# Layer 1 attention: keys and queries normalised straight from PSUM

**Profiler page.** The page is one execution under the profiler, slowest core; times in us unless marked ns, Lnnn a source line. Parts: engine busy times, 40 slices in busy tenths (PEclk is TensorE's granted clock), DMA queues, the critical chain, the costliest instruction groups (busy, mean ns, idle before and its releaser), DMA issues.

```text
span 426.3 us, 6682 instructions; the slowest of 8 cores (420.0 to 426.3 us)
## 1 busy us (share of the span) xinstructions
PE 340.7 (80%) x2274; PEld 296.1 (69%) x2274; DVE 323.2 (76%) x768; ACT 241.0 (57%) x459; POOL 192.5 (45%) x215
## 2 busy tenths in 40 slices
PE   0848795996998999984699996679999999763497
PEld 0726685986997888883599996457877778642375
DVE  2789898689588977664689998978698788824763
ACT  1432657675677867763266531665787676532353
POOL 2598577265546321022204543055557557613124
PEclk9965798998899999999599999599999999977579
DMA  7800201200013001002414455035422442304300
GB/s 198 279 27 19 81 12 48 91 2 0 2 31 119 2 1 51 0 2 98 128 71 162 161 151 153 0 98 150 144 63 92 149 153 80 118 0 175 118 2 7
DMA packets 8866, 34.51 MB, mean 81 GB/s; under 512 B 1472, under 2 KB 2048, under 8 KB 7424
## 3 DMA queue, kind: packets, MB, share of 16 engines
q1 hardware_dynamic: 8832, 34.08, 25.0%
HBM read 33.95 MB, written 0.07 MB: 80 GB/s over the span
## 4 chain that ended last, share of the span: by engine, by line
PE 36%; DVE 33%; issue 13%; DMA 5%; ACT 5%; POOL 5%; SPq 2%; DVEq 0%; ACTq 0%; POOLq 0%
PE PS L184 8%; PE PS L185 7%; PE PS L186 7%; DMA W_raw<-in_w_groups 4%; PE PS L552 3%; PE PS L670 3%; PE PS L682 3%; DVE KN L1549 3%; DVE PT_lo L1300 2%; DVE QT_hi L1499 2%; POOL rr L1804 2%; DVE KN L1277 2%; DVE MX L1376 2%; DVE W_lo L1431 2%; DVE V L1192 2%
## 5 line engine op out<-in xcount | busy, mean ns | idle before, releaser
L909 ACT ACTIVATE prob<-PS,NM,RQ 128x640 f32<-128x640 f32 (+1 forms) x32 | 30.0, 937 | 11.1 <-DVE NM L1379 11.0
L1879 POOL TENSOR_TENSOR W_lo<-W_raw,W_hi 128x1024 fp32r<-128x1024 f32 x8 | 21.4, 2675 | 31.6 <-ACT W_hi L959 31.6
L895 ACT ACTIVATE prob<-prob,RC 128x640 f32<-128x640 f32 (+1 forms) x32 | 28.2, 882 | 13.1 <-DVE RC L1295 13.0
L1804 POOL TENSOR_TENSOR rr<-vv,vec 128x2 f32<-128x2 f32 (+1 forms) x44 | 33.9, 771 | 3.5
L1549 DVE TENSOR_SCALAR KN<-KN,mv,rr 128x128 f32<-128x128 f32 (+1 forms) x64 | 31.6, 542 | 3.7 <-POOL rr L1804 3.4
L1300 DVE TENSOR_TENSOR PT_lo<-PS,PT_hi 128x640 fp32r<-128x640 f32 (+1 forms) x32 | 28.4, 886 | 7.0 <-ACT PT_hi L889 6.9
L1376 DVE TENSOR_REDUCE MX<-PS 128x1 f32<-128x640 f32 (+1 forms) x32 | 28.2, 882 | 5.6 <-PE PS L543 5.5
L552 PE MATMUL PS<-ident,prob 128*128 128x128 f32 x176 | 25.7, 283 | 7.0 <-DVE PT_lo L1300 7.0
L184 PE MATMUL PS<-PT_hi,V_hi 128*128 128x256 f32 x96 | 29.9, 312 | 1.4 <-DVE PT_lo L1300 1.3
L184 PE MATMUL PS<-W_hi,ctx_hi 128*128 128x256 f32 x96 | 29.3, 305 | 1.5 <-DVE ctx_lo L1332 1.5
L184 PE MATMUL PS<-W_hi,QT_hi 128*128 128x256 f32 (+2 forms) x96 | 29.5, 307 | 1.2 <-DVE QT_lo L1501 0.8
(11 more groups left out here) (272 smaller groups left out, 1227.0 us busy)
## 6 DMA issues: line engine op xcount, KB each, us to landing
W_raw<-in_w_experts SPq DMA_DIRECT2D x8, 1024.0 KB, 6.5
W_raw<-in_w_groups SPq DMA_DIRECT2D x14, 512.0 KB, 7.0
W_raw<-in_w_groups SPq DMA_DIRECT2D x8, 768.0 KB, 5.9
W_raw<-in_w_groups SPq DMA_DIRECT2D x3, 1024.0 KB, 6.7
W_raw<-in_w_experts SPq DMA_DIRECT2D x5, 608.0 KB, 5.1
W_raw<-in_w_groups SPq DMA_DIRECT2D x8, 256.0 KB, 6.7
XS<-in_w_experts SPq DMA_DIRECT2D x2, 608.0 KB, 4.3
V<-in_w_experts SPq DMA_DIRECT2D x1, 608.0 KB, 3.9
```

What stands on the lines that cost most here:

```text
L895: nc.scalar.activation(p, p, ACT.Copy, scale=RC[:, u % 4, 0:1]).then_inc(L0["pnorm"], 1)
L909: nc.scalar.activation(probs[t][:, 0:w], PS[:, base:base + w], ACT.Exp, bias=NM[:, u % 4, 0:1], scale=RQ[:, col:col + 1], accum_out=SM[:, ...
L1804: nc.gpsimd.tensor_tensor(root, vv[0:rows_, n % 2, 0:blocks], minus_half[0:rows_, :].broadcast_to([rows_, blocks]), ALU.pow).then_inc(L["r ...
L1879: nc.gpsimd.tensor_tensor(W.lo[:, at:at + EDN], W_raw[:, raw:raw + EDN], f32(W.hi[:, at:at + EDN]), ALU.subtract).then_inc(M0["dn_lo"], 1)
```

**Starting point.**

| what | value |
|---|---|
| median of 3 runs | 427.69 us (427.16 to 428.77) |
| the profiled execution's own time | 428.12 us |
| its span, slowest core | 426.3 us (cores 420.0 to 426.3) |
| TensorE matmul busy | 340.7 us (80%) |
| DVE busy | 323.2 us (76%) |
| ScalarE busy | 241.0 us (57%) |
| GpSimd busy | 192.5 us (45%) |
| chain that ended last | PE 36%, DVE 33%, issue 13%, DMA 5%, ACT 5%, POOL 5% |

**Computes.**

```
def _ln(x, w, b):
    mu = jnp.mean(x, axis=-1, keepdims=True)
    var = jnp.mean(jnp.square(x - mu), axis=-1, keepdims=True)
    return (x - mu) * jax.lax.rsqrt(var + EPS) * w + b
...
q  = _ln(q,  qln_w,  qln_b);   k  = _ln(k,  kln_w,  kln_b)      # per head, d = 128
qx = _ln(qx, qxln_w, qxln_b);  kx = _ln(kx, kxln_w, kxln_b)
core = _gqa(q, k, v)           # softmax(q k / sqrt(d)) v over the tokens
xout = _gqa(qx, kx, vx)        # the same over the 512 context rows
cat = jnp.concatenate([core, xout], axis=-1)
catq = _div_clamp_fp8(cat, proj_smooth)
return jnp.einsum('bsi,oi->bso', catq, wproj) * (proj_in_scale * proj_w_scale)
```

**Patch.** Keys and queries are no longer copied to SBUF: front1 and back1 read the bank. ScalarE copies only the values. A projection waits for the normalisation of the batch two before it, whose bank it takes over, instead of for its copy. On DVE the normalisation of batch 1 moves ahead of the statistics of batch 2.

```diff
-        def raw1_batch(k):
-            flat = (KN[:, 1, 0:256], KN[:, 1, 256:512], KN[0:OWN, 1, 512:1024], SQ[:, 0:256])[k]
-            return flat.rearrange("p (n d) -> p n d", d=P)
+        def projected1(k):
+            if k == 2:
+                return bank(2, rows=OWN).rearrange("p (n d) -> p n d", d=P)
+            return bank(2 + k % 2).rearrange("p (n d) -> p n d", n=2)[:, :, 0:P]
...
             def project1(i, k):
                 n, w0 = 4 * i + k, group_raw(i)
                 if n >= 2:
-                    pe.wait_ge(L1["raw"], n - 1)
+                    pe.wait_ge(L1["norm"], n - 1)
...
-            def raw1(i, k):
-                n = 4 * i + k
-                act.wait_ge(L1["proj"], n + 1)
-                if i >= 1:
-                    act.wait_ge(L1["norm"], n - 3)
-                if k == 2:
-                    nc.scalar.activation(raw1_batch(k), bank(2, rows=OWN).rearrange("p (n d) -> p n d", d=P), ACT.Copy)\
-                        .then_inc(L1["raw"], 1)
-                    return
+            def v_out1(i, k):
+                act.wait_ge(L1["proj"], 4 * i + k + 1)
                 if i >= 3:
                     act.wait_ge(L1["outt"], i - 2)
-                both, v0 = bank(2 + n % 2).rearrange("p (n d) -> p n d", n=2), (0, 2, None, CT)[k]
-                nc.scalar.activation(raw1_batch(k), both[:, :, 0:P], ACT.Copy)
-                nc.scalar.activation(V1[:, i % 3, v0:v0 + 2, :], both[:, :, P:256], ACT.Copy).then_inc(L1["raw"], 1)
+                v0 = (0, 2, None, CT)[k]
+                nc.scalar.activation(V1[:, i % 3, v0:v0 + 2, :],
+                                     bank(2 + k % 2).rearrange("p (n d) -> p n d", n=2)[:, :, P:256], ACT.Copy)\
+                    .then_inc(L1["v_out"], 1)
...
             def front1(i, k):
-                raw = raw1_batch(k)
+                raw = projected1(k)
                 if n >= 1:
                     dve.wait_ge(L1["aggr"], n)
-                dve.wait_ge(L1["raw"], n + 1)
+                if k == 2:
+                    dve.wait_ge(L1["proj"], n + 1)
+                else:
+                    dve.wait_ge(L1["v_out"], 3 * i + (1, 2, None, 3)[k])
...
             def back1(i, k):
-                raw = raw1_batch(k)
+                raw = projected1(k)
...
+                if new and i >= 0:
+                    back1(i + 1, 1)
                 if new:
                     front1(i + 1, 2)
                 if i == -1:
                     c_lo(1)
-                if new and i >= 0:
-                    back1(i + 1, 1)
                 if new:
                     front1(i + 1, 3)
                     back1(i + 1, 2)
```

More of the change, by code:

```diff
@@ L77 @@
               "v_hi roped rope_sum norm t_hi rowmax nmax rsum pt_lo o_lo x_done w_lo wo_lo var rstd v_lo t_lo").split()
-ATTN1_SEMS = ("proj raw sums aggr var rstd norm turned t_vec c_hi c_lo wo_hi wo_lo scores nmax prob rsum "
+ATTN1_SEMS = ("proj v_out sums aggr var rstd norm turned t_vec c_hi c_lo wo_hi wo_lo scores nmax prob rsum "
               "pnorm pt pt_out outt o_mul o_bf o_exp o_magic o_add o_q y x_scaled k_scaled x_done").split()
@@ L1082, in _ @@
                 if new:
-                    raw1(i + 1, 0)
+                    v_out1(i + 1, 0)
                 if now:
@@ L1089, in _ @@
                 if new:
-                    raw1(i + 1, 1)
+                    v_out1(i + 1, 1)
                 if i == -1:
@@ L1100, in _ @@
                     exp1(i)
-                if new:
-                    raw1(i + 1, 2)
                 if now:
@@ L1107, in _ @@
                 if new:
-                    raw1(i + 1, 3)
+                    v_out1(i + 1, 3)
                 if i + 3 < GROUPS1:
```

**After the run.** The edit cost 6.6% of the run time.

The changed kernel takes 455.46 us (median of 4 runs, 454.72 to 457.73) against 427.82 us before: a ratio of 1.0662, 95% interval 1.063 to 1.0693, so 27.6 us slower.

What follows compares the result with a forecast made beforehand. Nearly full, in-order TensorE in layer 1's attention was taken as the bound: 2.4 us late less 0.45 us gained is 1.9 us per group, over seven groups 13.3 us, giving 441 us, range 433 to 448.

Steps and rivals of the forecast that it cites:

- Its direction: Whole kernel: slower, with chance 0.89, against 0.06 for within 0.5% and 0.05 for faster.
- its first wait: Layer 1's attention: the token projection waits for the second context half's normalisation, behind GpSimd's root, and starts 2.4 us late.
- 0.45 us per group: First keys' normalisation, read from PSUM, was expected shorter; TensorE's wait of some 0.45 us for it would go in each group.
- the wait of the next group's first projection: That projection now also needs the queries' norm, expected at about the same moment, near 342.75; no added time was given.
- TensorE is nearly full and works in order: Layer 1's attention: TensorE busy 12.56 of 13 us, so a wait before one of its steps mostly lengthens the group.
- Moving batch 1's normalisation ahead of the queries' statistics: On DVE: this normalisation comes earlier but still needs GpSimd's root, behind the output quantisation; no cost for the queries was given.
- ScalarE's saved copies: ScalarE's copies of keys and queries go, but from an engine with slack; no gain in time was given for them.
- The load loop: Weight load of 8.35 us after the token projection, then ScalarE's split and copy; statistics, root and normalisation add about 2.2 us.

**Why the prediction was wrong.**

The main cause of the 27.6 us: two PSUM banks are held until their batch is normalised, so TensorE, which works in order and was nearly full, waits for a normalisation behind a reciprocal root that GpSimd computes late, and the work after the wait runs at about half the clock (granted 0.50 to 0.55). With the copies of the second context half's keys and of the queries both put back, the kernel took 433.65 us instead of 455.46; with one alone it took 455.3 or 448.8 us. With all copies kept and DVE in its new order, the new waits alone took the kernel from 433.3 to 461.0 us. The remaining 6 us are DVE's new order, which alone turns the kernel before into one of 433.3 us. The changed kernel with DVE's old order was not run.

The forecast was 441 us with a range to 448 us. Its direction and its first wait, that of the token projection, were right. Three of its steps failed: 0.45 us per group were taken off that wait, which was not to be had; the wait of the next group's first projection was put at nothing; and the lower clock behind a wait had no term. Point by point:

- TensorE is nearly full and works in order, so a wait put in front of a step lengthens the group. Right: with 12.56 of 13 us busy before, the groups grew from about 13 to about 18 us.
- The token projection starts 2.4 us later. Right in itself: from a group's first projection to its token projection it was 9.23 us before (329.60 to 338.83) and is 11.77 us now (347.05 to 358.82), 2.54 us more.
- Less 0.45 us gained from a faster normalisation of the first keys, so 1.9 us. This was the first step that failed. That normalisation did become faster, from 2.64 to 0.72 us beside GpSimd's subtraction, and TensorE reached the gap sooner; but the token projection waits for the root of batch 1, the second context half's keys, whatever TensorE does before, so the time was only spent in the gap. Nor did DVE's softmax work move up by it: the next instruction that reads SBUF took the stall in its place, 1.70 instead of 0.28 us.
- The queries' normalisation comes at about the same moment as the next group's first projection needs it. It comes too late: 0.79 us of wait in one group, 5.6 us in four waits over the stage. And it was taken for a side matter, while it is a second wait as large as the first: with the first removed it grew to 3.22 us.
- The clock had no term. This is the largest omission: after a wait of some 3.2 us the token projection ran at a granted clock of 0.50 to 0.55 and took up to 3.78 us instead of 2.05 us. It was on the chain with 6.1 us too much, and with TensorE kept busy by unused work in the gap the kernel took 449.6 us, 5.9 us less. The Trainium skill, page "TensorE: Matmul & The Clock Gate", section on HAM oscillation, describes a kernel whose work starts cold after each wait for data; this trace agrees, with the clock at 0.55 in the stretch behind the wait and 1.00 in the same stretch once the wait was filled. Here the wait was for another engine.
- Moving batch 1's normalisation ahead of the queries' statistics was counted as a help for the token projection and not as a cost for the queries. Alone it costs 5.6 us.
- ScalarE's saved copies bring nothing by themselves: right for the path, since with both waits gone and half the copies left out the time was that of the order alone (ratios 1.0155 and 1.0139). Under the waits, leaving them out and reading PSUM shortens the chain: 455.5 against 461.0 us.
- The load loop would grow by a like amount. It was no longer a limit: ScalarE waited 0.59 us for the load in the group shown.

The sum as it should have been is read from TensorE's time between the end of the stage's first token projection and the end of its last, seven groups later, before (core 4) and after (core 7), and from its waits in the same stretches:

```profile
277.30:366.93 89.63, 83.85 (x584) 67.62 (x583) 73.21 (x260) 63.01 (x145) 53.01 (x74) 1.00 0.34 111
...
PE PS L698 <- DVE KN L1549: 3.1, 7, 1.3
PE PS L694 <- DVE KN L1549: 2.1, 4, 1.0
```

```profile
277.52:395.63 118.11, 92.01 (x584) 77.71 (x583) 75.55 (x262) 55.66 (x117) 54.57 (x77) 0.91 0.25 84
...
PE PS L683 <- DVE KN L1545: 20.4, 7, 3.2
PE PS L184 <- DVE KN L1545: 5.6, 4, 2.5
```

The stretch grew by 28.5 us. The waits ahead of the token projections are 20.4 us, less 3.1 us of waits at the keys' transposes (L698) that went: 17.3 us, or 2.5 us per group, against the 1.9 us per group and 13.3 us of the prediction. The waits ahead of the next groups' first projections are 5.6 us, less 2.1 us at the queries' transposes (L694) that went: 3.5 us, against nothing. The same 584 matrix multiplications kept TensorE busy 8.2 us longer, at a mean clock of 0.91 instead of 1.00, against nothing. Together that is 29.0 us, within 0.5 us of the stretch. Part of the 8.2 us would otherwise have been spent waiting, which is why filling the gap won back only 5.9 us.

**What to carry to other kernels.**

A copy out of PSUM also buys the bank's early release; before it is dropped, ask which projection takes over that bank, and behind what the last reader of it stands on every engine in between, here a root in GpSimd's order behind unrelated work. When an in-order engine gets several new waits that hang on one late event, price them together: removing one can show little, as the next takes its place (0 or 6.6 us here, where removing both gave 21.8 us). And where a wait of a few microseconds is put ahead of TensorE work in a full stage, add the slower clock behind it to the sum; here that was 5.9 us of 27.6.

**What the runs showed of the hardware that was not expected.**

- The granted clock nearly halves within one group even in a stage where TensorE is busy most of the time (14.59 of 18.10 us): 1.00 in the 5.7 us that end with a wait of some 3 us, 0.55 in the next 3.8 us. 24 unused matrix multiplications in the gap, 3.13 us, kept it at 1.00.
- A normalisation of 128x128 that reads PSUM is not stalled by GpSimd's subtraction of two SBUF tensors: 0.72 us for two beside it, against 2.64 us for two that read SBUF. The stall is not gone but goes here to the next DVE instruction that reads and writes SBUF: the clip of the output, which went from 0.28 to 1.70 us. The Trainium skill has the two halves of this: "VectorE: DVE Perf Modes", section on why PSUM operands drop a tier, says that an operand in PSUM rules out the two-port mode, and "Advanced Engine Details and Errata", section VectorE Performance Modes, that the second port is shared with GpSimd. The trace agrees with both: beside the same subtraction of 2.4 us, the normalisation from SBUF and the clip stretched, and the normalisation from PSUM did not.
- Away from such a stall the read from PSUM is slightly dearer: the median of one normalisation, over tiles of 64 and 128 rows, was 398 ns from PSUM and 334 ns from SBUF. Statistics cost nearly the same, a mean of 288 and 282 ns for 128x128.
